# Graph layer: the application of a kernel row waits for the two halves of the transposed row separately

## The chip, the core and the metric

The kernel runs on one core of one Trainium2 chip. The metric is the device time of one execution in microseconds (us). The engines spoken of are TensorE (PE in the profile; its weight loads stand under PEld), VectorE (DVE), ScalarE (ACT) and the DMA queue of SyncE (SP).

## What is computed

The inputs are eight samples of 1024 rows of 512 features and one matrix of 1024 x 1024. A recurrent layer (1024 steps, one after the other) comes first, and a graph layer follows. The change touches the graph layer alone. Its reference, cut to what matters (`h` is the normalised and rectified output of the first layer):

```python
z_l = einsum('bnd,ed->bne', h, W_lang)
z_g = einsum('bnd,ed->bne', h, W_grav)
v   = einsum('bnd,ed->bne', h, W_V)
zn  = z_l / max(norm(z_l), EPS)
A_l = max(zn @ zn.T, 0) * not_eye
d2  = max(sq + sq.T - 2 * z_g @ z_g.T, 0)
A_g = exp(-d2 / (2 * sigma**2)) * not_eye
K_l, K_g = A_l * mask / degree, A_g * mask / degree   # mask is the matrix adj
K   = w_l * K_l + (1 - w_l) * K_g
out = x + einsum('bnd,ed->bne', K @ v, W_O)
```

## The kernel before

The recurrent layer fills the first 4.9 ms of the span. The graph layer is a loop over the eight samples (`with pe.Fori(0, B) as b`), one instruction stream for each engine, and semaphores between them. The order of each engine's work is written out by hand.

For one sample TensorE first makes the projections: 16 groups of 12 matmuls for `z`, then `v` (with `W_O` folded into its weights) and the transposed `zT`. Every factor is kept as a high and a low part of 16 bits, so `mm` issues three matmuls for each pair of blocks (`PART_PAIRS`: high x high, low x high, high x low), all into one PSUM bank. All of them stand under line 1195 in the profile, with the moving operand named before the stationary one.

Then come eight blocks of 128 rows, called **rows 0 to 7** here (`i` in the code). For row i the engines do this:

- TensorE, `sims(1, i)` and `sims(0, i)`: the two similarity matrices of this row of blocks, into the PSUM banks 2-3 and 0-1. Blocks left of the diagonal are transposed copies of earlier rows (line 1281).
- VectorE: `grav_add(i)` (line 1106, reads the sums of `sims(1, i)`), `lang_coef(i)`, `grav_adj(i)`, `kernel_rows(i)` (lines 1129 to 1138: the weighted row `K`, its maximum, its scaling), `lang(i)` (line 1093).
- TensorE, `transpose(i)`: eight transposes of `K` (line 1289) into the banks 4 and 5, four for each, and `KT_ps` is raised after each bank.
- ScalarE, `transposed(i)` (line 953): copies each bank into the high part `KT_hi`, one half of 512 columns at a time.
- VectorE, `transposed(i)` (line 1146): subtracts, for each half, and writes the low part `KT_lo`. Each of the two instructions raises `KT_done` by one.
- TensorE, `apply(i)`: 24 matmuls, 3 for each of 8 blocks j. Block j reads the columns j x 128 to j x 128 + 127 of `KT_hi` and `KT_lo`, so the blocks 0 to 3 read the first half and 4 to 7 the second. The bank is 6 or 7 in turn.
- VectorE, `out_rows(i)` (line 1155): scales, adds the input row and writes `o`, which SyncE stores.

TensorE's order in the loop over rows is: `sims(1, i+1)`, `transpose(i)`, `sims(0, i+2)`, `apply(i)`. In row 7 it is: four groups of transposes of the next sample's rows (`hT_rows(b+1, 0)`, line 1208), `transpose(7)`, four more such groups (`hT_rows(b+1, 4)`, each of which waits for a bank that `hT_second`, line 1017 on VectorE, has read), `apply(7)`. Then the loop branches back and the next sample's `z` begins.

VectorE's order is: `grav_add(i)`, `lang_coef(i)`, `transposed(i-1)`, `grav_adj(i)`, `kernel_rows(i)`, `lang(i+1)`, `out_rows(i-1)`, and in rows 0 to 3 also a part of the next sample's normalisation. After row 7 it does four `hT_second`, `transposed(7)`, `out_rows(6)`, four more `hT_second`, `out_rows(7)`.

`wait_ge` names a semaphore for which the next instruction of the engine waits. Where an instruction has two waits, one goes with it and the other becomes an instruction of its own ahead of it.

Of the kernel before, what the change touches and what calls it, by code (L numbers as in the profile page):

```python
# [13 lines left out]
P = 128  # L14
# [7 lines left out]
NT = T // P  # L22
# [10 lines left out]
START, DMA_START = 1, 16  # L33
# [30 lines left out]
def build(nc, x, adj, b1, W2, b2, W_lang, W_grav, W_V, W_O, gate_logit, log_sigma, out):  # L64
    ctx = ExitStack()
    with ctx:
        x1 = nc.dram_tensor("x1", (B, T, D), F32, kind="Internal").ap()

        def sb(stack, name, shape, dt=F32):
            return stack.enter_context(nc.sbuf_tensor(name, shape, dt))  # L70

        def sem(name):
            return ctx.enter_context(nc.semaphore(name))

        psum = ctx.enter_context(nc.psum_tensor("psum", [P, 8, 512], F32))
        bank = [psum[:, i, :] for i in range(8)]
# [721 lines left out]
        with ExitStack() as tmp:  # L798
# [5 lines left out]
            v = [sb(tmp, f"v_{n}", [P, NT, D], F16) for n in ("hi", "lo")]  # L804
            KT = [sb(tmp, f"KT_{n}", [P, T], F16) for n in ("hi", "lo")]
# [33 lines left out]
            K_ready, KT_ps, KT_hi, KT_done = sem("K_ready"), sem("KT_ps"), sem("KT_hi"), sem("KT_done")  # L839
            o_ps, o_done, out_scaled = sem("o_ps"), sem("o_done"), sem("out_scaled")  # L840
# [347 lines left out]

            @block.tensor
            def _(pe):  # L1190
                def mm(dst, pairs):

                    todo = [(l[i], r[j]) for l, r in pairs for i, j in PART_PAIRS]
                    for n, (l, r) in enumerate(todo):
                        last = nc.tensor.matmul(dst, l, r, start=n == 0, stop=n == len(todo) - 1)  # L1195
                    return last

                def parts(t, *index):
                    return [p[index] for p in t]

                every = slice(None)
# [12 lines left out]
                with pe.Fori(0, B) as b:  # L1214
                    for n in range(2 * NT):
                        if n < 4:
                            pe.wait_ge(hT_done, b * 8 + n + 5)
                        else:
                            pe.wait_ge(z_squared, b * (2 * NT) + n - 3)
                        mm(bank[z_bank(n)][:, :], [(parts(hT, every, k, slice((n % NT) * P, (n % NT + 1) * P)),  # L1220
                                                    parts(wT[1 - n // NT], every, k))
                                                   for k in range(KD)]).then_inc(z_ps, 1)
# [22 lines left out]
                    for q in range(2):  # L1245
                        for j in range(4):
                            last = nc.tensor.matmul(bank[4 + q][:, j * P:(j + 1) * P], ones[:, :],
                                                    K[:, (4 * q + j) * P:(4 * q + j + 1) * P],
                                                    start=j == 0, stop=True, skip_group_check=True)
                        last.then_inc(sq_ps, 1)  # L1250
                    for i in range(NT):
                        if i < 4:
                            pe.wait_ge(z_squared, b * (2 * NT) + 2 * NT - 3 + v_bank(i))
                        else:
                            pe.wait_ge(v_done, b * NT + i - 3)
                        mm(bank[v_bank(i)][:, :], [(parts(hT, every, k, slice(i * P, (i + 1) * P)), parts(wT[2], every, k))
                                                   for k in range(KD)]).then_inc(v_ps, 1)
                        zT_rows(2 * i)
                        zT_rows(2 * i + 1)
# [31 lines left out]
                            last.then_inc(KT_ps, 1)  # L1291

                    def apply(i):
                        pe.wait_ge(KT_done, b * (2 * NT) + (2 * i + 2 + START))
                        if i >= 2:
                            pe.wait_ge(o_done, b * NT + (i - 1 + START))
                        mm(bank[6 + i % 2], [(parts(KT, every, slice(j * P, (j + 1) * P)), parts(v, every, j))
                                             for j in range(NT)]).then_inc(o_ps, 1)

                    pe.wait_ge(v_done, b * NT + 6)  # L1300
                    sims(1, 0)
# [3 lines left out]
                    for i in range(NT):  # L1305
                        if i + 1 < NT:
                            sims(1, i + 1)
                        if i == 0:
                            sims(0, 1)
                        if i == NT - 1:  # L1310
                            pe.wait_ge(l_used, b * NT + (NT + START))
                            pe.wait_ge(g_added, b * NT + NT)
                            pe.wait_ge(g_used, (b + 1) * (NT - 1))
                            hT_rows(b + 1, 0)
                        transpose(i)
                        if i == NT - 1:
                            hT_rows(b + 1, 4)
                        elif i + 2 < NT:
                            sims(0, i + 2)
                        apply(i)  # L1320
# [24 lines left out]
```

## Time and profile before

| | us |
|---|---|
| median of 3 runs | 6393.89 |
| lowest and highest | 6393.76 and 6399.6 |
| the profiled execution, as timed | 6394.48 |
| its span in the profile | 6392.4 |

| engine | busy us | share of the span |
|---|---|---|
| PE | 5694.2 | 89% |
| PEld | 4664.9 | 73% |
| DVE | 4749.3 | 74% |
| ACT | 2586.8 | 40% |
| POOL | 233.1 | 4% |

The span is the time from the first to the last instruction; 2.1 us lie around it. The share of PE is a mean over both layers. A matmul of 512 columns is shown with 0.38 us, but the next one starts 0.216 us after it, since they are pipelined; so TensorE's ends are modelled, and an idle time in front of a matmul is counted from such a modelled end.

### The profile page before, as it was taken

How to read it: one execution, taken by the hardware profiler on the slowest of the kernel's cores; microseconds unless marked ns; L12 is line 12 of the kernel's file. 1: busy time of each engine (PE TensorE's matmuls, PEld its weight loads, DVE VectorE, ACT ScalarE, POOL GpSimd, SP SyncE). 2: the span in 40 equal slices, each digit the busy share in tenths (PEclk: the TensorE clock that was granted, in tenths of full speed). 3: DMA queues.
4: the chain of work that ended last, by engine and by line, in shares of the span. 5: the costliest groups of instructions: out<-in, count | busy, mean ns of one | idle time of the engine just before them, and what ended most of it. 6: DMA issues, size and time to landing. Idle time of an engine off the chain costs nothing. (4 is left out here: it accounts for less than half of the span.)

```text
span 6392.4 us, 347301 instructions
## 1 busy us (share of the span) xinstructions
PE 5694.2 (89%) x146116; PEld 4664.9 (73%) x146116; DVE 4749.3 (74%) x26632; ACT 2586.8 (40%) x11322; POOL 233.1 (4%) x1037
## 2 busy tenths in 40 slices
PE   7888888888888888888888888888888999999999
PEld 5888788878878887888788788878885555555555
DVE  7777778777878777787778787777775676555667
ACT  3444444444444444444444444444443333333333
POOL 0000000000000000000000000000000000000000
PEclk9999999999999999999999999999999999999999
DMA  2000000000000000000000000000001111011011
GB/s 97 11 17 11 18 21 11 17 11 17 11 21 11 17 11 18 11 21 18 11 17 11 18 11 21 11 18 11 17 11 55 35 41 34 31 34 37 27 41 37
DMA packets 66456, 143.30 MB, mean 22 GB/s; under 512 B 8448, under 2 KB 8448, under 8 KB 64896
## 3 DMA queue, kind: packets, MB, share of 16 engines
q1 hardware_dynamic: 64896, 120.88, 6.2%
q8 instruction: 1177, 19.28, 1.3%
q14 instruction: 383, 3.14, 0.2%
HBM read 87.04 MB, written 33.82 MB: 19 GB/s over the span
## 5 line engine op out<-in xcount | busy, mean ns | idle before, releaser
L629 PE MATMUL psum<-mem,w1m_hi 128*128 128x48 bf16 (+1 forms) x32768 | 1845.5, 179 | 515.0 <-DVE mem L398 488.5
L629 PEld LDWEIGHTS psum<-mem,w1m_hi 128*128 128x128 f16 x32768 | 1725.2, 95 | 707.1 <-DVE mem L398 679.2
L629 PEld LDWEIGHTS psum<-hid,w2t_hi 128*128 128x128 f16 x32768 | 1756.3, 96 | 213.2 <-DVE hid L573 212.2
L629 PE MATMUL psum<-hid,w2t_hi 128*128 128x48 bf16 (+1 forms) x32768 | 1870.6, 180 | 35.2 <-DVE hid L573 5.6
L629 PE MATMUL psum<-hid,w2t_lo 128*128 128x48 bf16 (+1 forms) x32768 | 1855.7, 178 | 1.2 <-issue 1.1
L629 PE MATMUL psum<-mem,w1m_lo 128*128 128x48 bf16 (+1 forms) x32768 | 1830.5, 178 | 0.0
L629 PEld LDWEIGHTS psum<-hid,w2t_lo 128*128 128x128 f16 x32768 | 1776.8, 96 | 1.0 <-issue 1.0
L629 PEld LDWEIGHTS psum<-mem,w1m_lo 128*128 128x128 f16 x32768 | 1747.4, 96 | 0.0
L338 ACT ACTIVATE hid<-pre_sum 128x16 f32<-128x16 f32 x4096 | 851.3, 216 | 1140.7 <-DVE pre_sum L566 1140.7
L573 DVE TENSOR_TENSOR hid<-hid 128x16 f32<-128x16 f32 x8192 | 1089.3, 171 | 149.7 <-DVE hid L573 11.0
L566 DVE TENSOR_REDUCE pre_sum<-psum 128x16 f32<-128x64 f32 x4096 | 862.2, 223 | 388.6 <-PE psum L629 388.5
L358 ACT ACTIVATE factors<-prod 128x16 f32<-128x16 f32 x2048 | 441.9, 216 | 892.4 <-DVE prod L367 892.1
L361 ACT ACTIVATE mem<-new 128x16 f32<-128x16 f32 x2048 | 457.9, 224 | 666.0 <-DVE new L374 666.0
L367 DVE TENSOR_REDUCE prod<-psum 128x16 f32<-128x64 f32 x2048 | 430.9, 210 | 314.0 <-PE psum L629 311.5
L374 DVE TENSOR_TENSOR_SCAN new<-factors,addends 128x48 f32<-128x48 f32 x2048 | 528.3, 258 | 66.3 <-ACT factors L358 2.1
L648 PE MATMUL psum<-tok_hi,w1t_lo 128*128 128x128 f16 x2056 | 448.8, 218 | 0.0
L648 PE MATMUL psum<-tok_lo,w1t_hi 128*128 128x128 f16 x2056 | 447.9, 218 | 0.0
L648 PE MATMUL psum<-tok_hi,w1t_hi 128*128 128x128 f16 x2056 | 445.6, 217 | 0.0
L381 DVE TENSOR_TENSOR addends<-prod,new 128x32 f32<-128x32 f32 x2048 | 394.0, 192 | 35.2
L392 DVE TENSOR_TENSOR mem<-new 128x16 f32<-128x16 f32 x2048 | 369.4, 180 | 35.5
L284 POOL COPY hist<-new 128x32 f32 x1024 | 228.7, 223 | 4517.4 <-DVE addends L602 4517.4
L398 DVE TENSOR_TENSOR mem<-mem 128x16 f32<-128x16 f32 x2048 | 351.4, 172 | 35.4
(216 smaller groups left out, 6794.0 us busy)
## 6 DMA issues: line engine op xcount, KB each, us to landing
xa<-in_x SPq DMA_DIRECT2D x72, 256.0 KB, 4.3
rows_l<-x SPq DMA_DIRECT2D x72, 256.0 KB, 4.6
xc<-in_x SPq DMA_DIRECT2D x68, 256.0 KB, 3.8
x<-xo SPq DMA_DIRECT2D x65, 256.0 KB, 2.9
xr<-x SPq DMA_DIRECT2D x64, 256.0 KB, 2.7
out<-o SPq DMA_DIRECT2D x64, 256.0 KB, 2.0
adj_sb<-in_adj SPq DMA_DIRECT2D x1, 4096.0 KB, 15.9
adj_m<-in_adj SPq DMA_DIRECT2D x1, 4096.0 KB, 15.3
```

The costliest lines, as they stand in the source:

```text
L338: nc.scalar.activation(hid[:, GT * g:GT * g + GT, 0, :], pre_sum[:, GT * g:GT * g + GT, :], ACT.Gelu, scale=inv_s12).then_inc(gelu_ready[g ...
L358: nc.scalar.activation(factors[:, 2 * h:2 * h + 2, :, 1], prod[:, 2 * h:2 * h + 2, :], ACT.Tanh, scale=half_inv_s2).then_inc(operands_read ...
L361: nc.scalar.activation(mem[:, 2 * h:2 * h + 2, 0, :], new[:, 2 * h:2 * h + 2, :, NEW], ACT.Copy).then_inc(mem_ready[h], 1)
L367: nc.vector.tensor_reduce(prod[:, 2 * h:2 * h + 2, :], p_ps[h].rearrange("p m s b -> p m b s"), AX.X, ALU.add).then_inc(psum_read[h], 1)
L374: nc.vector.tensor_tensor_scan(flat(new, k), flat(factors, k), flat(addends, k), 0.0, ALU.mult, ALU.add).then_inc(mem_new[h], 1)
L381: nc.vector.tensor_tensor(addends[:, k, :, 0:2], prod[:, k, :].unsqueeze(3).to_broadcast([P, 2, B, 2]), new[:, k, :, NEW].unsqueeze(3).to_ ...
L392: nc.vector.tensor_tensor(mem[:, k, 1, :], new[:, k, :, NEW], new_hi[:, k, :], ALU.subtract).then_inc(mem_r1[h], 1)
L398: nc.vector.tensor_tensor(mem[:, k, 2, :], mem[:, k, 1, :], mem_hi[:, k, 1, :], ALU.subtract).then_inc(mem_ready[h], 1)
L566: nc.vector.tensor_reduce(pre_sum[:, GT * g:GT * g + GT, :], y_ps[g].rearrange("p m s b -> p m b s"), AX.X, ALU.add).then_inc(ysum_ready[g ...
L573: nc.vector.tensor_tensor(hid[:, k, i + 1, :], hid[:, k, i, :], hid_hi[:, k, i, :], ALU.subtract).then_inc((hid_r1, hid_ready)[i][g], 1)
L629: last = nc.tensor.matmul(banks[m // per][:, at:at + W], w[i][:, k, m * P:(m + 1) * P], moving, start=first and m % per == 0 and i == 0, s ...
L648: last = nc.tensor.matmul(bank[6][:, half * FW + at:half * FW + at + FW // 2], w1t[w][:, k, m * P:(m + 1) * P], x[i][:, k, half * FW + at: ...
```

## The change

`mm` gets two more arguments, which say whether its first matmul opens the sum in the bank and whether its last one closes it. `apply(i)` is now issued in two calls of 12 matmuls, one for the blocks 0 to 3 and one for the blocks 4 to 7. The first call waits for the first of the two increments of `KT_done` of its row, the second for the second. The wait for `o_done` (rows 2 to 7) is now written ahead of both. The matmuls, their operands and their order are the same, and `o_ps` is raised once, after the last.

```diff
-                def mm(dst, pairs):
+                def mm(dst, pairs, opens=True, closes=True):
...
-                        last = nc.tensor.matmul(dst, l, r, start=n == 0, stop=n == len(todo) - 1)
+                        last = nc.tensor.matmul(dst, l, r, start=opens and n == 0,
+                                                stop=closes and n == len(todo) - 1)
...
                     def apply(i):
-                        pe.wait_ge(KT_done, b * (2 * NT) + (2 * i + 2 + START))
                         if i >= 2:
                             pe.wait_ge(o_done, b * NT + (i - 1 + START))
-                        mm(bank[6 + i % 2], [(parts(KT, every, slice(j * P, (j + 1) * P)), parts(v, every, j))
-                                             for j in range(NT)]).then_inc(o_ps, 1)
+                        for q in range(2):
+                            pe.wait_ge(KT_done, b * (2 * NT) + (2 * i + 1 + q + START))
+                            last = mm(bank[6 + i % 2], [(parts(KT, every, slice(j * P, (j + 1) * P)), parts(v, every, j))
+                                                        for j in range(4 * q, 4 * q + 4)], q == 0, q == 1)
+                        last.then_inc(o_ps, 1)
```

No other engine's instructions change in number, order or waits. On TensorE, the start of `apply(2)` stood like this before (all rows from 2 to 7 are alike; the semaphore named last goes with the matmul, the one ahead of it is the separate instruction):

```order
L1281 MATMUL psum<-ident,above_l 128x128 x4
L1195 MATMUL psum<-v_hi,KT_hi 128x512 [waits o_done,KT_done]
L1195 MATMUL psum<-v_lo,KT_hi 128x512
L1195 MATMUL psum<-v_hi,KT_lo 128x512
L1195 MATMUL psum<-v_hi,KT_hi 128x512
```

And this is the same place now:

```order
L1282 MATMUL psum<-ident,above_l 128x128 x4
L1195 MATMUL psum<-v_hi,KT_hi 128x512 [waits KT_done,o_done]
L1195 MATMUL psum<-v_lo,KT_hi 128x512
L1195 MATMUL psum<-v_hi,KT_lo 128x512
L1195 MATMUL psum<-v_hi,KT_hi 128x512
```

The two waits have changed places: that for `KT_done` is now the separate instruction, and that for `o_done` goes with the matmul. In the rows 0 and 1 there is no `o_done`, and the wait for `KT_done` goes with the matmul before and now.

The second place is the end of the loop on TensorE, from the last transposes of the next sample's rows to the first matmuls of `apply(7)`, before:

```order
L1208 MATMUL psum<-ident,rows_l 128x128 [waits hT_done]
L1208 MATMUL psum<-ident,rows_l 128x128 x3
L1294 REGISTER_ALU
L1195 MATMUL psum<-v_hi,KT_hi 128x512 [waits o_done,KT_done]
L1195 MATMUL psum<-v_lo,KT_hi 128x512
```

And the middle of `apply(7)` now, from its 10th matmul to its 14th:

```order
L1195 MATMUL psum<-v_hi,KT_hi 128x512
L1195 MATMUL psum<-v_lo,KT_hi 128x512
L1195 MATMUL psum<-v_hi,KT_lo 128x512
L1298 REGISTER_ALU
L1195 MATMUL psum<-v_hi,KT_hi 128x512 [waits KT_done]
L1195 MATMUL psum<-v_lo,KT_hi 128x512
```

The register instruction that stood ahead of `apply(7)` now stands between its halves; the rows 0 to 6 have the new wait at the 13th matmul without one. The number of TensorE's rows is the same.

## Rows read from the trace of the kernel before

**Rows 1.** Windows: length, busy us (count) by engine, clock, DMA share, GB/s.

```profile
0.00:4900.00 4900.00, 4288.81 (x138218) 3884.90 (x138219) 3800.09 (x24336) 2092.23 (x10393) 233.08 (x1037) 0.99 0.07 19
...
4900.00:6392.00 1492.00, 1405.42 (x7900) 780.04 (x7897) 949.22 (x2296) 494.62 (x930) 0.00 (x0) 1.00 0.11 35
```

**Rows 2.** Waits of TensorE, graph layer: us in total, times, longest us.

```profile
PE psum L1195 <- DVE KT_lo L1146: 58.0, 56, 2.3
...
PE psum L1195 <- issue: 11.1, 7, 1.7
```

**Rows 3.** Waits of VectorE, graph layer: the same columns.

```profile
DVE rows_g L1106 <- PE psum L1281: 6.5, 16, 0.4
```

**Rows 4.** Chain that ended last, one sample: start us, us, what.

```profile
5394.81 7.30 PE psum L1195 x36
...
5402.11 0.56 PE psum L1281 x5
...
5426.28 7.04 PE psum L1195 x24
...
5438.16 6.65 PE psum L1195 x30
```

**Rows 5.** Timeline, VectorE: start us, us, operation, [idle before <- releaser].

```profile
5393.47 1.28 DVE L1146 TENSOR_TENSOR KT_lo<-psum,KT_hi 128x512 f16<-128x512 f32 x2
...
5436.82 1.28 DVE L1146 TENSOR_TENSOR KT_lo<-psum,KT_hi 128x512 f16<-128x512 f32 x2
```

**Rows 6.** The tile KT_lo: its writer, ns min/median/max, first and last start.

```profile
L1146 DVE TENSOR_TENSOR KT_lo<-psum,KT_hi x128: 678/682/686, 4975.1 to 6383.0; 128x512 f16<-128x512 f32 x128
```

**Rows 7.** Timeline, TensorE: how each application of a row begins.

```profile
5366.84 0.49 PE L1281 MATMUL psum<-ident,above_l 128*128 128x128 f32 x3
...
5367.17 0.38 PE L1195 MATMUL psum<-v_hi,KT_hi 128*128 128x512 f16 x1
...
5380.87 0.39 PE L1195 MATMUL psum<-v_hi,KT_hi 128*128 128x512 f16 x1 [0.87 <-DVE KT_lo L1146]
...
5394.81 0.39 PE L1195 MATMUL psum<-v_hi,KT_hi 128*128 128x512 f16 x1 [2.19 <-DVE KT_lo L1146]
...
5405.82 0.39 PE L1195 MATMUL psum<-v_hi,KT_hi 128*128 128x512 f16 x1 [0.33 <-DVE KT_lo L1146]
...
5416.31 0.39 PE L1195 MATMUL psum<-v_hi,KT_hi 128*128 128x512 f16 x1 [0.85 <-DVE KT_lo L1146]
...
5426.28 0.39 PE L1195 MATMUL psum<-v_hi,KT_hi 128*128 128x512 f16 x1 [2.30 <-DVE KT_lo L1146]
...
5438.16 0.39 PE L1195 MATMUL psum<-v_hi,KT_hi 128*128 128x512 f16 x1 [0.47 <-DVE KT_lo L1146]
```

**Rows 8.** Timeline, both engines: what TensorE ends and VectorE begins.

```profile
5401.95 0.71 PE L1281 MATMUL psum<-ident,rows_g 128*128 128x128 f32 x5
...
5402.70 0.62 DVE L1106 SCALAR_TENSOR_TENSOR rows_g<-psum,ss,half_sq 128x384 f32<-128x384 f32 x1 [0.42 <-PE psum L1281]
...
5413.18 0.48 DVE L1106 SCALAR_TENSOR_TENSOR rows_g<-psum,ss,half_sq 128x256 f32<-128x256 f32 x1 [0.38 <-PE psum L1281]
...
5443.14 0.38 PE L1195 MATMUL psum<-v_hi,KT_lo 128*128 128x512 f16 x1
...
5443.29 0.10 PEld L1195 LDWEIGHTS psum<-wT_grav_hi,hT_hi 128*128 128x128 f16 x1 [0.27 <-issue]
...
5443.66 0.75 DVE L1155 SCALAR_TENSOR_TENSOR o<-psum,out_scale,xr 128x512 f32<-128x512 f32 x1 [2.51 <-PE psum L1195]
```

**Rows 9.** Timeline of TensorE, then a window: a group's end, the half clock.

```profile
5385.85 0.38 PE L1195 MATMUL psum<-v_hi,KT_lo 128*128 128x512 f16 x1
...
5386.06 0.38 PE L1195 MATMUL psum<-zT_g_hi 128*128 128x512 f16 x1
...
5428.39 0.63 PE L1195 MATMUL psum<-v_lo,KT_hi 128*128 128x512 f16 x1
...
5427.20:5430.60 3.40, 3.40 (x10) 1.19 (x9) 3.21 (x6) 0.00 (x0) 0.00 (x0) 0.50 0.00 0
```

## The prediction, made before the changed kernel ran

> **What bounds the kernel now.** I read the windows first. The recurrent layer takes 4.9 ms, and the change doesn't touch it; in the 1492 us of the graph layer TensorE is busy for 1405 [rows 1]. So TensorE's idle time there is small, and the waits say where it is: 58.0 us in 56 waits end with the subtraction that makes `KT_lo`, the longest 2.3 [rows 2]. That is one in every row of the eight samples but row 1. This is the wait that the change cuts. The 58 us are not the gain, though. The two engines wait for each other in turn, and what is saved on one is lost at the next wait if the other was late for its own reasons. So I follow one sample (the third; the same waits repeat in the others within 0.03 us), row by row, with the chain and the timeline.
>
> In the rows 0 to 3 VectorE has the next sample's normalisation to do as well, and doesn't wait for TensorE once row 1 has begun. What TensorE gains there it loses at its next wait for `KT_lo`. From row 3 on the chain runs in turn over both: `apply(3)` and the sums of `sims(1, 5)`, 7.30 us and 0.56 us, and then `grav_add(5)` on VectorE [rows 4]. `grav_add` waits so twice in each sample, 16 times and 6.5 us in all [rows 3]: 0.42 in row 5 and 0.38 in row 6 [rows 8]. From `apply(6)` the chain stays with TensorE and what it hands on directly: 7.04 us with the matmuls of `apply(6)` and the first transposes behind it, the next sample's transposed rows over ScalarE and VectorE, `KT_lo` of row 7, and 6.65 us with `apply(7)` and the next `z` [rows 4]. What TensorE is ahead by at `apply(7)` it keeps for good: the projections behind it are its own work.
>
> **The gain of one hand-over.** `KT_lo` is written by two instructions which take 1.28 us together [rows 5] and 0.68 each [rows 6]. The first half is thus ready 0.60 us before the second. The first 12 matmuls take 12 x 0.216 = 2.6 us (0.216 is the distance of two starts, as from 5385.85 to 5386.06 [rows 9]), so the second half is always ready 2.0 us before it is needed, and the new wait in the middle never blocks. What hides it is the first half itself; without that cover it would cost up to 0.6.
>
> Against the 0.60 stands the swap of the two waits in the rows 2 to 7. Before, the wait for `KT_done` goes with the matmul, and `apply(3)` starts 0.06 after the subtraction ends (5393.47 + 1.28 = 5394.75, and 5394.81) [rows 5, 7]. Now that wait is an instruction of its own. TensorE's rows show no such wait that blocked. VectorE's do: `grav_add(5)`, with its wait attached, starts 0.04 after TensorE's last transpose (5401.95 + 0.71 = 5402.66, and 5402.70), while `out_rows(7)`, whose last wait is a separate one, starts 0.14 after the last matmul (5443.14 + 0.38 = 5443.52, and 5443.66) [rows 8]. I take the difference, 0.10, for TensorE too. The bounds are 0 and 0.2. A hand-over then gains 0.60 - 0.10 = 0.50.
>
> The Trainium skill (Advanced Engine Details and Errata, Network/Comms) says that reading a semaphore's value from the sequencer takes 50 to 100 ns on this chip. By the lower end, an estimate from that page, a hand-over would gain 0.55, and nothing below would change its sign.
>
> **Row by row.**
>
> Rows 0 to 2: no gain. VectorE doesn't wait for TensorE there, and each `KT_lo` comes when VectorE gets to it. TensorE starts `apply(2)` 0.50 earlier (it had waited 0.87 [rows 7]) and then waits 0.50 longer for row 3.
>
> Row 3: TensorE waits 2.19 [rows 7], VectorE sets the start. `apply(3)` starts 0.50 earlier. `grav_add(5)` had waited 0.42 for TensorE [rows 8], so VectorE is ahead by 0.42 from there; 0.08 is lost.
>
> Row 4: `KT_lo` is 0.42 earlier, and `apply(4)` by 0.42 + 0.50 = 0.92. Can TensorE be ready by then? It had waited 0.33 from the modelled end of its transposes. In row 1, where nothing is waited for, the application starts 0.16 before that end (5366.84 + 0.49 = 5367.33, and 5367.17) [rows 7]. So it could have begun 0.33 + 0.16 = 0.49 earlier, and it is 0.50 ahead from row 3: 0.99, enough. `grav_add(6)` had waited 0.38; VectorE is now ahead by the smaller of 0.42 + 0.38 = 0.80 and 0.92, that is 0.80.
>
> Rows 5 and 6: VectorE doesn't wait for TensorE any more. `KT_lo` is 0.80 earlier, each application 0.80 + 0.50 = 1.30, and TensorE has waited 0.85 and 2.30 there [rows 7], so that it is ready.
>
> Row 7: the transposes of the next sample's rows start behind `apply(6)`, 1.30 earlier, and ScalarE and VectorE wait for them, so `KT_lo` of row 7 is 1.30 earlier. `apply(7)` gains another 0.50; it had waited 0.47 + 0.16 = 0.63 [rows 7], which covers it. Together **1.80 us a sample**.
>
> Behind it the loop branches back. The first weight load of the next `z` comes late for a reason that is not a semaphore (idle 0.27, "issue") [rows 8], and 11.1 us in seven stalls of this kind follow inside the `z` [rows 2]: there TensorE's instruction stream itself is the limit. The register instruction that now stands between the halves of `apply(7)` lies on it. Its price is between 0 and 0.10 (the distance of a separate instruction above); I take 0.10. So seven samples keep 1.70 and the last one, which has nothing behind it but its output, 1.80.
>
> **Sum:** 7 x 1.70 + 1.80 = 13.7 us. The profiled execution was timed at 6394.48, so 6380.8. The median of the runs before is 0.6 lower; the forecast goes to 6380.5, between the two.
>
> **What it leaves open: the clock.** In three of the eight samples, the third, fifth and eighth, a part of `apply(6)` runs at half clock: starts 0.427 apart instead of 0.216, a matmul shown with 0.63 [rows 9]. In the third the granted clock is 0.50 (1.2 of 2.4 GHz) over 3.4 us, which costs half of that, 1.7. What the engine did before was to wait 2.30 us [rows 7]. The change doesn't shorten this wait, since TensorE comes to it and leaves it 1.30 earlier; nor the 2.19 of row 3. I therefore keep three such stretches, but the number can change with where the waits fall. None at all would be 5.1 us less, all eight 8.5 us more.
>
> The Trainium skill (TensorE: Matmul & The Clock Gate, Part 1) says that the gate sets the clock by how busy the engine has recently been. By that rule shorter waits mean fewer falls: if the five waits of under a microsecond mattered, the three falls would go and the time would be 6375.7. In the rows, the clock fell only behind the long wait.
>
> **Rivals.**
>
> *More of the long waits are followed by half clock.* The wait of row 3 is nearly as long (2.19), and a separate wait instruction lengthens both by 0.10. Each further fall adds 1.7: two give 6384.2, five 6389.3. For it: it happened in 3 of 8. Against: never in row 3. Fewer of them is as possible: 6375.7 to 6379.1.
>
> *VectorE's two waits of 0.4 are not TensorE's to give.* If another thing is late there as well, VectorE gains nothing, and only the hand-overs of `apply(6)` and `apply(7)` count: 0.50 + 0.50 - 0.10 = 0.90 a sample, 7.3 us in all, 6387.2. Against: `grav_add(5)` starts 0.04 after the last transpose.
>
> *It doesn't do what it says:* the first matmul still starts with the second half (if ScalarE or the order of the increments set it). Then only the swap is left, 0.10 in four hand-overs on the path (rows 3, 4, 6, 7), 3.2 us slower: 6397.7.
>
> *Slower than before:* the wait inside the sum breaks TensorE's overlap, and each application pays for it in its middle. At a group's end where a satisfied wait stands (the first matmul of `sims(1, 4)`), the next start comes after 0.21, as always [rows 9], so the nearest row says 0. It decides from 0.50 us an application, where it eats the hand-over. The four applications on the path make 32 in all; at 1.0 us, above the 0.87 of row 2's whole wait, it is 32 x 0.50 = 16 us slower, 6410. 
>
> **How the numbers follow.** The forecast as worked out has a chance of 0.52 (6378 to 6383, by the bounds of the 0.10 terms: with both at 0 it is 16.0 us and 6378.5, with 0.2 for each hand-over about 12 us). More half clock 0.16, less of it 0.11, VectorE not gaining 0.11, no effect 0.05, slower 0.05. The 8 in 10 reach from no half clock to five more stretches: 6375.7 to 6389.3. A measurement of this kernel tells about 0.2% from no change, 12.8 us. The forecast is at 13.7, so close to this bound that about two thirds of its chance lie beyond it: 0.35, with 0.11 of less half clock and a little of the rest, 0.48 in all. Within 0.2% 0.46, slower 0.06.
>
> **What would show it.** In the changed profile the gap between the first subtraction's end and `apply(3)` should be about 0.15 (0.06 would show that the separate wait is free); `grav_add(5)` and `grav_add(6)` should wait for nothing; the waits for `KT_lo` should be gone in the rows 4 and 7, about halved in row 5 (TensorE comes 0.92 earlier and starts 1.30 earlier), and stay at 2.2 and 2.3 in the rows 3 and 6; the 13th matmul should start 0.216 after the 12th. A sample should last 1.7 us less. It would be wrong if the 13th starts late, if one of the `grav_add` still waits, or if the number of stretches at 0.50 isn't three.

## The result and the profile after

| | median us | lowest to highest | runs |
|---|---|---|---|
| before, in the same session | 6397.55 | 6391.21 to 6413.1 | 16 |
| changed | 6384.78 | 6381.13 to 6388.68 | 16 |

The ratio is 0.9978 with an interval of 0.9971 to 0.9985. Of 6397.55 that is 14.1 us less (9.6 to 18.6), where the sum had 13.7; the two medians differ by 12.8. The whole interval lies on the faster side. Its middle lies just beyond 0.2%, the size below which the forecast would not tell a kernel from an unchanged one, and 0.2% itself lies inside the interval. The forecast of 6380.5 was added up from earlier runs of before (6393.9 to 6394.5); here before took 6397.55 and the changed kernel 6384.78, which is 4.3 above the forecast and inside its range.

The profiled execution of the changed kernel was timed at 6388.68, the highest of its 16. That of before was timed at 6394.48, below the median of 6397.55. So the two traces differ by only 5.8 us, and a reader who compared their spans alone would halve the effect. What the change does is read sample by sample.

The waits of TensorE and VectorE in the graph layer of the changed kernel, in the columns of [rows 2, 3]:

```profile
PE psum L1195 <- DVE KT_lo L1146: 44.7, 32, 2.2
...
PE psum L1195 <- issue: 14.1, 13, 2.0
...
DVE rows_g L1106 <- PE psum L1282: 4.8, 3, 1.6
```

The 56 waits for `KT_lo` have become 32, that is four in each sample: rows 2, 3, 5 and 6. VectorE's 16 waits in `grav_add`, 0.4 each, are gone. Three are left, each in a sample with a half-clock stretch. The waits that end with "issue" have grown from 7 to 13.

The timeline of the second sample has the rows 3 to 7 of the change (start us, us, operation, idle before and its releaser); the columns are those of [rows 5, 7, 8]:

```profile
5206.23 1.28 DVE L1146 TENSOR_TENSOR KT_lo<-psum,KT_hi 128x512 f16<-128x512 f32 x2
...
5207.06 0.38 PE L1195 MATMUL psum<-v_hi,KT_hi 128*128 128x512 f16 x1 [2.21 <-DVE KT_lo L1146]
...
5209.43 0.38 PE L1195 MATMUL psum<-v_hi,KT_lo 128*128 128x512 f16 x1
...
5209.65 0.38 PE L1195 MATMUL psum<-v_hi,KT_hi 128*128 128x512 f16 x1
...
5214.29 0.75 DVE L1155 SCALAR_TENSOR_TENSOR o<-psum,out_scale,xr 128x512 f32<-128x512 f32 x1
...
5214.95 0.61 DVE L1106 SCALAR_TENSOR_TENSOR rows_g<-psum,ss,half_sq 128x384 f32<-128x384 f32 x1
...
5217.57 0.38 PE L1195 MATMUL psum<-v_hi,KT_hi 128*128 128x512 f16 x1
...
5227.58 0.38 PE L1195 MATMUL psum<-v_hi,KT_hi 128*128 128x512 f16 x1 [0.38 <-DVE KT_lo L1146]
...
5237.46 0.38 PE L1195 MATMUL psum<-v_hi,KT_hi 128*128 128x512 f16 x1 [2.23 <-DVE KT_lo L1146]
...
5246.31 1.28 DVE L1146 TENSOR_TENSOR KT_lo<-psum,KT_hi 128x512 f16<-128x512 f32 x2
...
5247.13 0.38 PE L1195 MATMUL psum<-v_hi,KT_hi 128*128 128x512 f16 x1
```

`apply(3)` starts in the middle of the pair of subtractions: the first ends at 5206.23 + 0.68 = 5206.91, and the matmul starts 0.15 later. The 12th matmul of the application starts at 5209.43 and the 13th, the first with the new wait, at 5209.65: nothing blocks in the middle. `grav_add(5)` follows `out_rows(3)` without a wait, and the applications 4 and 7 have no idle time in front of them either. They still start 0.15 to 0.16 behind the first subtraction (in row 7 at 5247.13, after 5246.31 + 0.68 = 5246.99): the idle time is gone because TensorE's modelled end now lies later than that. The waits of the rows 3 and 6 are still 2.21 and 2.23.

The chain that ended last, same sample (start us, us, what), beside [rows 4]:

```profile
5206.93 0.14 issue
5207.06 7.29 PE psum L1195 x36
5214.35 0.55 PE psum L1282 x5
5214.90 0.87 PE psum L1290 x8
5215.77 1.31 PE psum L1195 x12
5217.08 0.66 PE psum L1282 x6
5217.73 5.20 PE psum L1195 x24
...
5227.44 0.14 issue
...
5237.33 0.14 issue
```

After the sums of `sims(1, 5)` the chain no longer goes over to VectorE: it stays on TensorE through the transposes and the whole of row 4. That goes by modelled ends; since `apply(4)` also starts 0.16 behind its first subtraction, TensorE and VectorE are about level there. In front of the rows 3, 5 and 6 stand 0.14 of "issue", the hand-over through the separate wait.

**The samples in numbers.** From all samples whose part in question has no half clock, means in us; "step" is the time from the first subtraction of one row to that of the next:

| | step 3 to 4 | 4 to 5 | 5 to 6 | 6 to 7 | `KT_lo`(7) to `apply(7)` | together |
|---|---|---|---|---|---|---|
| before | 11.02 | 10.49 | 9.97 | 10.20 | 1.34 | 43.01 |
| changed | 10.51 | 10.01 | 9.88 | 9.68 | 0.83 | 40.91 |

The gain is 2.10 a sample where 1.80 was forecast. From the start of the next `z` to the first subtraction of the next sample's row 3 it is 140.2 in both kernels. Between the two, at the loop's end, the changed kernel loses something. The branch at TensorE's sequencer (operation, duration ns min/median/max, first and last start) was before and is now:

```profile
L1214 PEldq COMPARE_BRANCH  x8: 83/3622/3869, 5060.9 to 6385.2; - x8
```

```profile
L1215 PEldq COMPARE_BRANCH  x8: 83/4056/4341, 5061.6 to 6379.6; - x8
```

The mean of the seven branches that are taken went from 3.66 to 4.08, so 0.42 is lost where 0.10 was forecast. TensorE's own idle time says the same: the waits that end with "issue" sum to 14.1 instead of 11.1, 3.0 more, or 0.43 for each of the seven. Net 2.10 - 0.42 = 1.68 in a sample, where the forecast has 1.70. The same rows also give the loss in this execution: from the first branch to the last it is 6385.2 - 5060.9 = 1324.3 before and 6379.6 - 5061.6 = 1318.0 now, 6.3 less over seven samples, where 7 x 1.68 = 11.8 would be expected.

The rest is half clock. The window of the whole graph layer and those of two stretches (length, busy us and count by engine, clock, DMA share, GB/s):

```profile
4900.00:6387.00 1487.00, 1410.21 (x7905) 783.14 (x7903) 947.44 (x2296) 497.04 (x931) 0.00 (x0) 0.99 0.10 35
5018.60:5021.90 3.30, 3.30 (x9) 1.13 (x8) 2.68 (x8) 0.30 (x1) 0.00 (x0) 0.50 0.01 2
5633.00:5636.30 3.30, 3.30 (x9) 1.07 (x9) 0.00 (x0) 0.64 (x2) 0.00 (x0) 0.50 0.43 135
```

There are seven such stretches instead of three: behind the wait of row 3 in the samples 1, 3 and 5, behind that of row 6 in 4 and 6, and at the beginning of `z` after the samples 4 and 7. Each is about 3.4 long, like the one of [rows 9], and costs about half of that: a step with one is 1.6 to 1.7 longer than the same step without. Three more of them between the first branch and the last (six against three) are 5.1 of the 11.8 - 6.3 = 5.5 that are missing. Those of `z` are a new kind:

```profile
5628.69 0.38 PE L1195 MATMUL psum<-v_hi,KT_lo 128*128 128x512 f16 x1
5629.46 0.39 PE L1195 MATMUL psum<-wT_grav_hi,hT_hi 128*128 128x512 f16 x1 [0.39 <-issue]
...
5630.55 0.38 PE L1195 MATMUL psum<-wT_grav_hi,hT_lo 128*128 128x512 f16 x1
5632.90 0.58 PE L1195 MATMUL psum<-wT_grav_hi,hT_hi 128*128 128x512 f16 x1 [1.98 <-issue]
5633.29 0.63 PE L1195 MATMUL psum<-wT_grav_lo,hT_hi 128*128 128x512 f16 x1
```

TensorE stands for 0.39 at the branch, makes six matmuls, stands for 1.98, and then the matmuls are shown with 0.63.

### The profile page after: what moved, and what is told of

Its sections match the earlier page's. It is cut to its first block and busy times, and to the rows that moved or that the text cites. A ratio compares the mean times of both kernels' runs of the same rounds, so it can differ in the third digit from the quotient of the medians.

```text
span 6386.9 us, 347301 instructions
## 1 busy us (share of the span) xinstructions
PE 5698.8 (89%) x146116; PEld 4670.1 (73%) x146116; DVE 4747.8 (74%) x26632; ACT 2588.6 (41%) x11322; POOL 233.0 (4%) x1037
```

## The experiments

Three questions came out of the traces: what the two changes of `apply` are worth singly, where the 0.42 at the loop's end comes from, and what the half clock costs. Kernels with the same time of before in the table ran in one session. Of the kernels with a ratio of 0.9962 and less there are 5 runs each, of the others 11. In the table, "row 3 to `apply(7)`" is the last column of the table above (43.01 before), "branch" the mean of the seven branches (3.66 before), and "stretches" counts those at half clock in the graph layer of the profiled execution, without what follows the last matmul.

| | median us | before, same session | ratio (interval) | row 3 to `apply(7)` | branch | stretches |
|---|---|---|---|---|---|---|
| swap_only | 6403.18 | 6398.57 | 1.0007 (0.9998 to 1.0016) | 43.31 | 3.78 | 5 |
| split_attached | 6387.91 | 6398.57 | 0.9981 (0.9972 to 0.9990) | 40.75 | 4.14 | 5 |
| split_not_row7 | 6386.83 | 6398.57 | 0.9980 (0.9971 to 0.9989) | 41.41 | 3.67 | 5 |
| split_rows_6_7 | 6388.99 | 6398.57 | 0.9984 (0.9975 to 0.9993) | 42.21 | 4.06 | 1 |
| split_filled | 6370.55 | 6394.14 | 0.9962 (0.9948 to 0.9975) | 40.81 | 4.01 | 0 |
| before_filled | 6386.63 | 6394.14 | 0.9988 (0.9979 to 0.9997) | 43.00 | 3.63 | 0 |
| high_parts_first | 6362.39 | 6394.14 | 0.9951 (0.9937 to 0.9964) | 39.57 | 4.00 | 0 |
| second_wait_row7 | 6393.27 | 6394.14 | 0.9999 (0.9990 to 1.0008) | 43.00 | 3.67 | 3 |
| register_ahead | 6382.62 | 6396.47 | 0.9977 (0.9968 to 0.9986) | 40.89 | 4.00 | 5 |
| high_parts_by_halves | 6365.87 | 6396.47 | 0.9947 (0.9934 to 0.9961) | 39.57 | 4.01 | 2 |

**Swap alone.** The kernel before, with its two waits in the new order, and no split:

```diff
 def apply(i):
-    pe.wait_ge(KT_done, b * (2 * NT) + (2 * i + 2 + START))
     if i >= 2:
         pe.wait_ge(o_done, b * NT + (i - 1 + START))
+    pe.wait_ge(KT_done, b * (2 * NT) + (2 * i + 2 + START))
```

> The kernel before with one edit: in apply(i) the wait for o_done is written ahead of the one for both halves of KT_done, so that the latter becomes the separate instruction in rows 2 to 7. Theory (a separate wait that blocks costs 0.10 us more than an attached one): apply(3) starts 0.16 after the second subtraction ends instead of 0.06, the same in rows 4, 6 and 7; these four lie on the path, so 0.4 us a sample and 3.2 us in all slower than before, ratio 1.0005. Rival (the swap is free): 0.06 stays, ratio 1.0000. If the longer stay of the loop's branch comes with the swap, the branch takes 4.08 us here too, against 3.67 before.

The applications 3 to 6 start 0.15 after the second subtraction's end instead of 0.06, and a sample is 43.31 - 43.01 = 0.30 longer. Each of the four steps from row 3 to row 7 is 0.07 longer; in row 7 the gap stayed at 0.06, which is why it isn't 0.4. `grav_add` waits 0.50 and 0.46 instead of 0.42 and 0.38, as it must if it is TensorE that it waits for. The time is 0.07% longer, with an interval that includes no change; 8 x 0.30 is 2.4 us, 0.04%, inside it. This execution also has five stretches of half clock, two more than that of before.

**Split without the swap.** The changed kernel with the wait for `KT_done` ahead again, so that `o_done` becomes the separate wait:

```diff
 def apply(i):
-    if i >= 2:
-        pe.wait_ge(o_done, b * NT + (i - 1 + START))
     for q in range(2):
         pe.wait_ge(KT_done, b * (2 * NT) + (2 * i + 1 + q + START))
+        if i >= 2 and q == 0:
+            pe.wait_ge(o_done, b * NT + (i - 1 + START))
```

> The changed kernel with one edit: the wait for the first half of KT_done is written ahead of that for o_done, so that it goes with the first matmul again. Theory: the hand-over falls from 0.16 to 0.06; apply(6) and apply(7) each gain 0.10 (in rows 3 and 4 VectorE no longer waits for TensorE), 0.2 us a sample, 1.6 us in all, ratio to before 0.9975 against 0.9978 of the changed kernel. Rival: the same time as the changed kernel, because the end of the loop waits for its instructions and not for KT_lo.

The hand-over is 0.06 again (0.08 in row 4, where TensorE itself is hardly ready earlier) and a sample 0.16 shorter than in the changed kernel (40.75 against 40.91). That is two hand-overs of 0.09, the two that the forecast counted. In the whole time, 8 x 0.16 = 1.3 us are too little to be seen: 0.9981 and 0.9978 can't be told apart.

**Split in the rows 0 to 6 only.** In row 7 both halves wait for the second increment, at the first matmul:

```diff
     for q in range(2):
-        pe.wait_ge(KT_done, b * (2 * NT) + (2 * i + 1 + q + START))
+        if i < 7:
+            pe.wait_ge(KT_done, b * (2 * NT) + (2 * i + 1 + q + START))
+        elif q == 0:
+            pe.wait_ge(KT_done, b * (2 * NT) + (2 * i + 2 + START))
```

> The changed kernel, but row 7 waits for both halves at once; rows 0 to 6 are split. The split of row 7 is worth 0.52 us at its hand-over. Theory A (the separate register instruction and the second wait of row 7 are what makes the branch at the loop's end last 4.08 us instead of 3.67): the branch goes back to 3.67, and the kernel is within 1 us of the changed one, ratio to before 0.998. Theory B (the longer branch comes from an instruction fetch that starts just ahead of it, and the split of row 7 has nothing to do with that): the branch stays at about 4.1 and the kernel is 0.5 us a sample, 4 us in all, slower than the changed one, ratio 0.9985.

Row 3 to `apply(7)` is 0.50 longer than in the changed kernel, the hand-over of row 7, and the branch is back at 3.67. So the 0.42 comes with the split of `apply(7)`, and of the 0.50 that this split gives, 0.1 is left. The whole time says the same: it is that of the changed kernel (0.9980 and 0.9978). The branch row of this kernel, to be set beside the two above:

```profile
L1215 PEldq COMPARE_BRANCH  x8: 83/3596/3949, 5062.6 to 6377.1; - x8
```

**Split in the rows 6 and 7 only.** Here the rows 0 to 5 wait for the second subtraction as before, though with the swapped waits, and VectorE should keep its waits if TensorE is what it waits for:

```diff
     for q in range(2):
-        pe.wait_ge(KT_done, b * (2 * NT) + (2 * i + 1 + q + START))
+        if i >= 6:
+            pe.wait_ge(KT_done, b * (2 * NT) + (2 * i + 1 + q + START))
+        elif q == 0:
+            pe.wait_ge(KT_done, b * (2 * NT) + (2 * i + 2 + START))
```

> The changed kernel, but only rows 6 and 7 are split; rows 0 to 5 wait for both halves at once, with the separate wait. Theory (VectorE's two waits of 0.4 us in grav_add(5) and grav_add(6) are TensorE's to give): both stay, at about 0.5 each with the later hand-over, and only the two hand-overs of rows 6 and 7 are left, 1.0 us a sample less 0.2 for the swap in rows 3 and 4 and less 0.4 at the branch: 0.4 us a sample, 3 us faster than before, ratio 0.9995. Rival (VectorE gains nothing from the split of the rows 3 to 5): the same as the changed kernel, 0.9978.

The waits of VectorE and TensorE of this kernel, graph layer:

```profile
PE psum L1195 <- DVE KT_lo L1146: 52.4, 48, 2.2
...
DVE rows_g L1106 <- PE psum L1282: 8.8, 16, 1.6
```

VectorE keeps its 16 waits, 0.50 and 0.45 long; the 1.6 stands behind the one stretch of half clock. Row 3 to `apply(7)` is 42.21, so the split of the rows 6 and 7 gives 0.80, and that of the rows up to 5 adds 1.30. VectorE's waits were thus TensorE's to give, and it takes the earlier `apply(3)` and `apply(4)` to give them. The whole time was lower than 0.80 - 0.4 a sample lets expect: 0.9984, 10 us. This execution has one stretch of half clock, and two fewer than before are 3.4 us; with the 3.6 from the samples (8 x 0.80 - 7 x 0.40) that is 7.0, inside the interval (4.5 to 16).

**Without half clock.** Eight matmuls whose result is overwritten run ahead of `apply(3)` and `apply(6)`, in the time that TensorE waits anyway. Once on the changed kernel:

```diff
     if i >= 2:
         pe.wait_ge(o_done, b * NT + (i - 1 + START))
+    if i in (3, 6):
+        for _ in range(8):
+            nc.tensor.matmul(bank[6 + i % 2], v[0][:, 0, 0:P], v[0][:, 0, :], start=True, stop=True)
```

> The changed kernel with eight added matmuls of 512 columns ahead of apply(3) and of apply(6), between the waits for o_done and KT_done: they write a sum into the row's own bank which the row's first matmul overwrites. Eight take 8 x 0.216 = 1.7 us of the waits of 2.2 us. Theory (the half clock follows TensorE's waits of 2.2 us): no stretch at 0.50 in the rows 3 and 6 any more; the changed kernel's traces have three to five such, 1.6 us each, so 5 to 8 us faster than the changed kernel, ratio to before 0.9970. Rival 1 (the stretches don't hang on these waits): as many as before, ratio 0.9978. Rival 2 (the added matmuls reach into the start of the application): slower than the changed kernel by up to 8 x 2 x 0.2 us.

and once on the kernel before, with the wait for `KT_done` of these two rows behind the eight:

```diff
-    pe.wait_ge(KT_done, b * (2 * NT) + (2 * i + 2 + START))
+    if i not in (3, 6):
+        pe.wait_ge(KT_done, b * (2 * NT) + (2 * i + 2 + START))
     if i >= 2:
         pe.wait_ge(o_done, b * NT + (i - 1 + START))
+    if i in (3, 6):
+        for _ in range(8):
+            nc.tensor.matmul(bank[6 + i % 2], v[0][:, 0, 0:P], v[0][:, 0, :], start=True, stop=True)
+    if i in (3, 6):
+        pe.wait_ge(KT_done, b * (2 * NT) + (2 * i + 2 + START))
```

> The kernel before with the same eight added matmuls ahead of apply(3) and apply(6) and nothing else but the place of the waits in these two rows (o_done, the added matmuls, then both halves of KT_done). Theory: its stretches at half clock go too, three in the profiled execution and more in the median one (6397.5 against 6394.5 us), 1.7 us each: 5 to 8 us faster than before, ratio 0.9990. Rival: unchanged, 1.0000.

The window and the waits of split_filled:

```profile
4900.00:6370.00 1470.00, 1423.87 (x8020) 790.46 (x8017) 945.17 (x2289) 496.15 (x928) 0.00 (x0) 1.00 0.10 35
```

```profile
PE psum L1195 <- DVE KT_lo L1146: 15.6, 32, 0.8
...
PE psum L1195 <- issue: 12.8, 12, 2.1
```

And the waits of before_filled:

```profile
PE psum L1195 <- DVE KT_lo L1146: 30.2, 56, 0.9
...
PE psum L1195 <- issue: 10.6, 7, 1.8
```

Neither execution has a stretch at half clock, in row 3, row 6 or the `z`, though TensorE still stalls for up to 2.1 in the `z`. The undisturbed samples are as long as without the eight (43.00 and 43.01), or a little shorter (40.81 and 40.91, since `o_done` now goes with the first of the eight and the wait for `KT_done` with the matmul again). TensorE is busy for longer (1423.87 in this window, 1410.21 in the changed kernel's) and the kernel is faster: before_filled by 7.5 us against its own before, split_filled by 23.6. These two differ by 16.1 us, the split without the clock in it. The traces give 8 x (43.00 - 40.81) - 7 x (4.01 - 3.63) = 14.9. Against the changed kernel the filling is worth about 0.9978 - 0.9962 = 0.0016 of 6396, 10 us, across two sessions and with wide intervals; against before it is 7.5 (1.9 to 13). These intervals are too wide to say whether the changed kernel loses more by half clock than the kernel before, as the one profiled execution of each would have it. Expected were 5 to 8 for each. The three to five stretches that were expected of the changed kernel are seven in its profile, five of them in these rows.

**Another order that needs the low half later.** The kernel before with its application in another order: first all 16 matmuls that read `KT_hi`, which ScalarE has ready earlier, then the 8 that read `KT_lo`:

```diff
-    pe.wait_ge(KT_done, b * (2 * NT) + (2 * i + 2 + START))
+    pe.wait_ge(KT_hi, b * (2 * NT) + (2 * i + 2))
     if i >= 2:
         pe.wait_ge(o_done, b * NT + (i - 1 + START))
-    mm(bank[6 + i % 2], [(parts(KT, every, slice(j * P, (j + 1) * P)), parts(v, every, j))
-                         for j in range(NT)]).then_inc(o_ps, 1)
+    for n, part in enumerate((0, 0, 1)):
+        if n == 2:
+            pe.wait_ge(KT_done, b * (2 * NT) + (2 * i + 2 + START))
+        for j in range(NT):
+            last = nc.tensor.matmul(bank[6 + i % 2], KT[part][:, j * P:(j + 1) * P],
+                                    v[n % 2][:, j, :], start=n == 0 and j == 0,
+                                    stop=n == 2 and j == NT - 1)
+    last.then_inc(o_ps, 1)
```

> The kernel before with another apply(i): it waits for ScalarE's two copies of the high part (KT_hi), makes the 16 matmuls that read KT_hi alone, then waits for both halves of KT_lo and makes the other 8. Theory (TensorE's wait for KT_lo is what the chain loses, and VectorE sets the pace in the rows 0 to 5): VectorE's side gains the same 1.07 us as in the changed kernel; apply(6) starts as soon as TensorE and KT_hi are ready, 1.5 us earlier than in the changed kernel, until VectorE's hT_second sets the pace; in sum 1.1 us a sample or 9 us faster than the changed kernel, and 5 us more if the waits of 2.2 us and with them the stretches at half clock go: ratio to before 0.996. Rival (nothing but the 0.50 of a hand-over is to be had, as VectorE is the bound): the same as the changed kernel, 0.998.

The waits of TensorE in this kernel:

```profile
PE psum L1289 <- DVE K L1137: 16.5, 16, 1.3
...
PE psum L1301 <- ACT KT_hi L953: 5.9, 8, 0.7
...
PE psum L1301 <- DVE KT_lo L1146: 1.4, 8, 0.2
```

Of 58.0 us of waiting for `KT_lo`, 1.4 are left. `apply(3)` starts 3.1 before the end of the first subtraction, and no wait of TensorE for VectorE is longer than 1.3; this execution has no stretch at half clock. Row 3 to `apply(7)` is 39.57, 3.44 less than before and 1.34 less than in the changed kernel, where 1.1 was expected. The whole time is 0.9951, 31.8 us by the medians, more than twice what the change brought. The samples give 8 x 3.44 - 7 x 0.34 = 25.1 of it; three stretches of half clock, which before has and this execution hasn't, would be another 5.

One more kernel also makes the two waits for `KT_hi` separately for the halves (the wait at j = 0 and at j = 4 of the first pass):

```diff
-    pe.wait_ge(KT_hi, b * (2 * NT) + (2 * i + 2))
...
         for j in range(NT):
+            if n == 0 and j % 4 == 0:
+                pe.wait_ge(KT_hi, b * (2 * NT) + (2 * i + 1 + j // 4))
```

> The kernel with the high parts first (0.9951), but its first 8 matmuls wait for the first half of KT_hi alone and the next 8 for the second, which ScalarE writes 0.49 us later. Theory: in row 6, where KT_hi is what the application waits for, it starts 0.49 less 0.10 for the separate wait earlier, and TensorE carries that to the end of the sample unless VectorE's hT_second sets the pace: 0 to 0.4 us a sample, 0 to 3 us faster than with the high parts first, ratio to before 0.9947 to 0.9951. Rival: the separate wait costs more than the half gives in rows 3 to 5, 1 us slower.

The undisturbed samples are the same to the last digit (39.57), and 0.9947 and 0.9951 can't be told apart. The wait for `KT_hi` in high_parts_first was 0.7 at the longest, and what it held back was not on the path. Splitting it bought nothing.

This execution has two stretches of half clock. The timeline of TensorE shows what stood before the second:

```profile
6322.62 1.09 PE L1289 MATMUL psum<-ident,K 128*128 128x128 f32 x8 [1.24 <-DVE K L1137]
6324.25 0.30 PE L1195 MATMUL psum<-zT_l_hi 128*128 128x256 f16 x1 [0.53 <-ACT above_l L957]
```

A wait of 1.24, the transposes, and one of 0.53, then the half clock from 6324.4 on. The same two waits stand in the other samples too, and only in two did the clock fall. These two stretches cost less: each sample with one is 40.45 from row 3 to `apply(7)`, 0.88 more than the others, as TensorE is ahead of VectorE there and loses that lead first: `apply(4)` then starts 1.0 behind the first subtraction's end, and in the other samples 0.6 ahead of it.

**The loop's end.** The forecast blamed the register instruction that the change puts between the halves of `apply(7)`. First a second wait by itself: before, with a wait on a semaphore that is long satisfied at the 13th matmul of `apply(7)` (the same 24 matmuls follow, in two groups of 12):

```diff
+    for q in range(2):
+        if i == NT - 1 and q:
+            pe.wait_ge(K_ready, b * NT + (i + 1 + START))
...
```

> The kernel before with one more wait, for a semaphore that has long been raised, at the 13th matmul of apply(7), without a register instruction there. Theory A (a second wait inside the last application makes the branch at the loop's end last longer): the branch lasts 4.08 us instead of 3.66, 0.4 us a sample, ratio 1.0005. Theory B (it is the register instruction between the halves, or the earlier start): the branch stays at 3.66 and the 13th matmul starts 0.216 after the 12th, ratio 1.0000.

The branch is 3.67: no effect, and none on the time (0.9999). Then the changed kernel with one more satisfied wait ahead of `apply(7)`, which brings the register instruction back in front of it:

```diff
 def apply(i):
+    if i == NT - 1:
+        pe.wait_ge(vlink, b * (2 * NT) + (2 * i + 2 + START))
     if i >= 2:
```

> The changed kernel with one more wait ahead of apply(7), for a semaphore that has long been raised and with the same number as the wait in the middle, so that the register instruction stands ahead of apply(7) again and not between its halves. The split and the earlier start stay. Theory A (the register instruction between the halves makes the branch at the loop's end last 4.08 us instead of 3.66): the branch falls to 3.66, 0.4 us a sample, 3 us in all faster than the changed kernel. Theory B (it comes with the earlier start of apply(7) or with its second real wait): the branch stays at 4.0 to 4.1 and the time is that of the changed kernel.

The branch stays at 4.00. So the register instruction is not the cause.

The DMA records tell what the branch ends behind. In every one of the 84 branches that are taken in the twelve profiles, a packet of 16 KB of the kind "instruction" lands while the branch lasts, and the branch ends 1.1 to 1.6 behind the last of them (1.43 in the mean before, 1.42 in the changed kernel). These are the packets of the second sample (count, MB, share of 16 engines' time), first before in the window 5250.5 to 5250.6:

```profile
q8 instruction: 1, 0.02, 55.9%
```

and then changed in the window 5250.0 to 5250.1:

```profile
q8 instruction: 1, 0.02, 54.9%
```

The shares make them 0.89 and 0.88 long (0.559 x 16 x 0.1). The branches began at 5249.5 and 5248.5, so the packet starts 1.1 behind the branch before and 1.5 behind it now. The means of seven:

| | packet starts behind the branch's start | takes | branch |
|---|---|---|---|
| before | 1.09 | 1.14 | 3.66 |
| split_not_row7 | 1.23 | 1.02 | 3.67 |
| changed | 1.59 | 1.07 | 4.08 |
| split_rows_6_7 | 1.58 | 1.06 | 4.06 |
| register_ahead | 1.59 | 1.00 | 4.00 |
| high_parts_first | 1.08 | 1.55 | 4.00 |

The branch itself starts 1.4 after `apply(7)` in all of them. Measured from the last 16 transposes of the next sample's rows (L1208 before, L1209 now), `apply(7)` starts 0.50 earlier in the changed kernel (1.88 instead of 2.38), and the branch ends at 7.37 instead of 7.47. The packet, too, starts at the same place: 2.38 + 1.42 + 1.09 = 4.89 behind these transposes before, and 1.88 + 1.41 + 1.59 = 4.88 now. So the branch starts earlier, and the packet and its end do not. In high_parts_first it is the packet that takes longer, at the same time as the 256 KB of `out_rows(6)` are stored (they begin 0.8 behind the branch's start and last until 2.9 to 3.9). That the branch waits for this packet is read from the order in all 84; no kernel here moves the packet by itself.

## Why the prediction was right, and where it was not

**Right: the hand-over.** 0.60 less 0.10 was forecast, and the rows show 0.60 less 0.09. The gap after the subtraction went from 0.06 to 0.15 with the swap alone, and back to 0.06 when only the swap was undone. Reading the price of a separate wait from another engine's rows was good enough here.

**Right: the cover of the second half.** The 13th matmul starts 0.216 after the 12th in every sample. The slower rival had needed 0.50 here. The Trainium skill (TensorE: Matmul & The Clock Gate, Part 2, step by step) says that the load of the next weights is pulled ahead; here a wait in the middle that is already satisfied cost nothing that the rows show.

**Right: where the waits go.** Gone in the rows 4 and 7, 0.85 to 0.38 in row 5 (forecast: about half), unchanged at 2.2 in the rows 3 and 6; `grav_add(5)` and `grav_add(6)` wait for nothing where the clock is full. split_rows_6_7 shows the reason: without the earlier `apply(3)` VectorE keeps its waits. The rival that they are not TensorE's to give has fallen, and so has the one that the change doesn't do what it says (hand-over at the first subtraction's end).

**Mis-sized: the term of VectorE.** Forecast 0.80 (0.42 + 0.38), measured 1.08 (11.02 to 10.51, 10.49 to 10.01, 9.97 to 9.88). The step that failed is "VectorE is ahead by 0.42 from there; 0.08 is lost": nothing is lost. `grav_add(5)` used to start 0.75 + 0.42 = 1.17 after `out_rows(3)` and now starts 0.66 after it (5214.29 to 5214.95), which is 0.51. VectorE can begin its next instruction 0.09 before the shown end of the last, and the idle time is counted from that end. The same 0.09 comes again at `grav_add(6)`. Most of the 0.09 between the rows 5 and 6 is this, too: `grav_add(7)` started 0.74 after `out_rows(5)` before, with no idle time shown, and 0.67 after it now.

**Mis-sized, and its cause wrong: the loop's end.** Forecast 0.10 (bounds 0 and 0.10), measured 0.42. The step that failed is "the register instruction that now stands between the halves of `apply(7)` lies on it". register_ahead moves it back and the loss stays; second_wait_row7 adds the wait without the earlier start and there is no loss; split_not_row7 takes the split from row 7, and the loss goes. high_parts_first, whose `apply(7)` also starts earlier and has a wait inside, loses 0.34 too. Another sentence of the forecast failed with it: "What TensorE is ahead by at `apply(7)` it keeps for good". It keeps the 1.60 that it already had at the transposes, and of the last 0.50 it keeps 0.1, since the branch ends behind a packet of instructions that came no earlier when `apply(7)` did. What sets the start of that packet is not shown.

These two errors, +0.30 and -0.32 in a sample, cancel. That the forecast net of 1.70 met the measured 1.68 is partly luck.

**Wrong: "I therefore keep three such stretches".** The profiled execution had seven; the four other split kernels without filling had five, five, one and five (split_attached, split_not_row7, split_rows_6_7, register_ahead). It was said that row 3 had never had one; here it had three. One profile was too little for that: swap_only and second_wait_row7, which don't split the wait, have one there each. The reason given, that the wait isn't shortened, is true and does not suffice: the waits of the rows 3 and 6 are as long as before (2.21 and 2.23 against 2.19 and 2.30), and the falls behind them come in another pattern. What is shown is that they follow waits. In all 36 stretches of the twelve profiles the clock falls at the end of a wait or in the first matmuls behind it: 34 times the last wait is 1.96 to 2.39 long, twice it is the pair of 1.24 and 0.53. With eight matmuls in the two longest, none occurs in either kernel, though that is one profile of each. The Trainium skill's rule (TensorE: Matmul & The Clock Gate, Part 1) that the gate goes by how busy the engine has recently been agrees with this. The inference that shorter waits of under a microsecond would mean fewer falls (6375.7) is not borne out: 24 waits went, and the falls didn't. Why the clock falls in one sample and not in its neighbour with the same waits stays open.

In sum: the ratio gives 14.1 us, and the undisturbed samples 8 x 2.10 - 7 x 0.42 = 13.9. What half clock adds to that or takes from it on the mean over many runs is inside the interval of the ratio (9.6 to 18.6), and one profile for each kernel doesn't tell it.

## What to carry to other kernels

Where one engine hands a tile to another in parts and the reader works longer on a part than the writer does, wait for the parts one by one: where the hand-over lies on the path, the gain is the writer's time for the rest, minus 0.09 if the wait that is late becomes the separate instruction. So write the late one first (the rows show this 0.09; the whole time was too noisy to). Ahead of a loop's end look first at what the branch waits for: here the hand-over of the last row gave 0.1 of its 0.50. Better still, look at what each factor waits for and let the products that need the late operand come last: that brought 31.8 us where the split by halves brought 14.1, or 25.1 and 13.9 by the undisturbed samples. And where TensorE waits for 2 us again and again, price the clock too, by putting matmuls without use into the wait: they cost nothing here, and the kernel before became 7.5 us faster.

## What the runs showed of the hardware that was not expected

- Idle time on VectorE counted from the end of an instruction of 0.75 is 0.09 less than what an earlier release gives back.
- Half clock can begin behind a wait of 2.2 us on TensorE, behind a stall of 1.98 with 0.39 of idle six matmuls earlier, and behind 1.24 and 0.53 with eight transposes between. It lasts 3.4 and costs 1.6 to 1.7 where TensorE sets the pace, 0.88 where it had a lead. Equal waits in other samples had none. The profiles of the two filled kernels have none at all, though stalls of up to 2.1 in the `z` were left.
- The branch that closes TensorE's loop takes 3.6 to 3.8 us at its sequencer (means), and 4.0 to 4.1 in all kernels whose `apply(7)` starts before the second subtraction is done. It ends 1.1 to 1.6 behind the landing of a 16 KB packet of instructions, 84 times out of 84; the branch that is not taken, at the end of the last sample, takes 0.08.
